# Eight-core chain of expert mixture, state-space scan, attention and recurrence: nine blocks fused into two, rotary tables scaled on other engines

## The diff under test

- The eight blocks behind the opening become one. The three `layer_norm_phase` blocks are replaced by `norm_front`, which the later stages used already; every stage now gets a step (a semaphore and its counts) of the stage before it to wait on, in two halves of 256 tokens.
- The mixture's sum `X + result`, its `xh` and `xl` are written in halves; its `xh` waits for the halves of the norm, and its first one or two weight chunks are rounded (`begin`) before `xh` (in the second mixture before the norm). The state-space layer's first two input projections run half by half. The filler products at the end of a mixture go from 3 to 1.
- The rotary tables have a buffer outside the experts' space for layer 0; it is loaded behind the state-space layers. ScalarE scales it at the end of the second mixture, and GpSimd scales layer 1's behind its last rotation of layer 0. VectorE scales none.
- In an attention layer the first value product moves to another PSUM bank and no longer waits for XN; at the end of the gated MLP of layer 0 `multiply(5)` comes ahead of `shift_new(0)`.

```diff
@@ -280,21 +224,16 @@
         high = pr.step("hidden_high", CHUNKS - PLAIN)
         low = pr.step("hidden_low", CHUNKS - PLAIN)
         down = pr.step("down", CHUNKS)
-        added = pr.step("added", 1)
+        added = pr.step("added", 2)
+        half = [slice(s * T // 2, (s + 1) * T // 2) for s in range(2)]
         routed = [0]
         steps = moe_schedule()[FIRST_STEPS:]
 
         def set_of(j):
             return (j - SHARED) // SET_CHUNKS
 
-        with nc.Block() as block:
...
@@ -334,8 +273,10 @@
                     dve.tensor_tensor(wgl[:, q % GATE_RING, :], raw[:, q, 0:2 * P], wgh[:, q % GATE_RING, :].bitcast(F32),
                                       ALU.subtract).then_inc(w_low.sem, 1)
 
-                dve.wait_ge(parts.sem, parts.at(1))
-                dve.tensor_tensor(xl[:, :], XN[:, :], xh[:, :].bitcast(F32), ALU.subtract).then_inc(parts_low.sem, 1)
+                for s in range(2):
+                    dve.wait_ge(parts.sem, parts.at(s + 1))
+                    dve.tensor_tensor(xl[:, half[s]], XN[:, half[s]], xh[:, half[s]].bitcast(F32),
+                                      ALU.subtract).then_inc(parts_low.sem, 1)
...
@@ -450,11 +392,11 @@
 
                     dve.wait_ge(pr.mask_in, 16)
                     dve.tensor_copy(pr.mask[:, :], pr.ffn_raw[:, 0:T])
-                dve.wait_ge(down.sem, down.at(CHUNKS))
-                dve.tensor_tensor(X[:, :], X[:, :], ps[:, OUT, :], ALU.add).then_inc(added.sem, 1)
-
-            @block.tensor
-            def _(pe):
+                for s in range(2):
+                    dve.wait_ge(down.sem, down.at(CHUNKS))
+                    dve.tensor_tensor(X[:, half[s]], X[:, half[s]], ps[:, OUT, half[s]], ALU.add).then_inc(added.sem, 1)
+
+            def tensor(pe):
                 def gates(q):
                     s, k = q % GATE_RING, q % 2
                     if q < POOL_LOWS:
...
@@ -499,14 +441,15 @@
                 def routing_logits():
                     pe.wait_ge(pr.gate_in, 48)
                     for t in range(NT):
+                        pe.wait_ge(ready.sem, ready.at(2 * t // NT + 1))
                         last = pe.matmul(ps[:, TURN, t * E:(t + 1) * E], lhsT=XN[:, t * P:(t + 1) * P], rhs=pr.gate_w[:, :],
                                          start=True, stop=True)
                     last.then_inc(logits.sem, 1)
-                    pe.wait_ge(parts.sem, parts.at(1))
+                    pe.wait_ge(parts.sem, parts.at(2))
 
...
@@ -547,18 +490,21 @@
                 plain_down_product(CHUNKS - 2)
                 down_product(CHUNKS - LAG)
                 plain_down_product(CHUNKS - 1)
-                keep_busy(pr, pe, 2, 3)
-
-            @block.scalar
-            def _(act):
-                def high_part(q):
-                    for g, (lo, hi) in enumerate(GROUPS):
-                        if q == lo:
-                            act.wait_ge(pr.loaded[g], 16)
-                    if q >= GATE_RING:
-                        act.wait_ge(gate_up.sem, gate_up.at(q + 1 - GATE_RING))
-                    act.activation(wgh[:, q % GATE_RING, :], raw[:, q, 0:2 * P], ACT.Copy).then_inc(w_high.sem, 1)
-
+                keep_busy(pr, pe, 2, 1)
+
+            def high_part(act, q):
+                for g, (lo, hi) in enumerate(GROUPS):
+                    if q == lo:
+                        act.wait_ge(pr.loaded[g], 16)
+                if q >= GATE_RING:
+                    act.wait_ge(gate_up.sem, gate_up.at(q + 1 - GATE_RING))
+                act.activation(wgh[:, q % GATE_RING, :], raw[:, q, 0:2 * P], ACT.Copy).then_inc(w_high.sem, 1)
+
+            def begin(act):
+                for q in range(begun):
+                    high_part(act, q)
+
+            def scalar(act):
                 def silu_gate(q):
                     act.wait_ge(gate_up.sem, gate_up.at(q + 1))
                     if q >= 2:
@@ -581,44 +527,46 @@
                     act.activation(score[:, :, :].rearrange("p t e -> p (t e)"), ps[:, TURN, 0:NT * E],
                                    ACT.Sigmoid).then_inc(scored.sem, 1)
...
 
-                act.activation(xh[:, :], XN[:, :], ACT.Copy).then_inc(parts.sem, 1)
-                high_part(0)
+                for s in range(2):
+                    act.wait_ge(ready.sem, ready.at(s + 1))
+                    act.activation(xh[:, half[s]], XN[:, half[s]], ACT.Copy).then_inc(parts.sem, 1)
                 scores()
-                high_part(1)
+                if begun < 2:
+                    high_part(act, 1)
...
@@ -641,14 +589,15 @@
                             down_high(j)
                             hidden_high(j)
                     if q is not None and q + AHEAD < CHUNKS:
-                        high_part(q + AHEAD)
+                        high_part(act, q + AHEAD)
                     if first is not None and q in FIRST_SPLIT:
                         first.high(act, (FIRST_SPLIT.index(q),))
 
                 act.preload_act_table_set(LOG_EXP)
-
...
@@ -859,8 +808,13 @@
                     pe.matmul(ps[:, c, :], lhsT=in_w[:, c * P:(c + 1) * P], rhs=XN[:, :], start=True,
                               stop=True).then_inc(xz.sem, 1)
 
-                for c in range(HALF):
-                    in_project(c)
+                for s in range(PIECES):
+                    pe.wait_ge(ready.sem, ready.at(s + 1))
+                    for c in range(HALF):
+                        last = pe.matmul(ps[:, c, piece[s]], lhsT=in_w[:, c * P:(c + 1) * P], rhs=XN[:, piece[s]],
+                                         start=True, stop=True)
+                        if s == PIECES - 1:
+                            last.then_inc(xz.sem, 1)
 
...
@@ -1457,13 +1409,34 @@
         self.w_low = pr.step("f_first_low", len(FFN_PIECES))
         self.next_high = pr.step("f_next_high", len(FFN_PIECES))
         self.next_split = pr.step("f_next_low", len(FFN_PIECES))
+        self.scaled = []
+        for layer in range(2):
+            self.scaled.append(pr.step("f_rot_scaled", 4))
+            self.scaled[layer].end()
 
     def load(self, sp):
+        load_ffn(self.pr, sp, self.ffn)
         self.load_tables(sp, 0)
 
     def load_tables(self, sp, layer):
         pr = self.pr
-        sp.dma_start(pr.rot[:, layer, :, :].rearrange("p c t -> p (c t)"), pr.tables).then_inc(pr.tables_in[layer], 16)
+        sp.dma_start(pr.rot[layer][:, :, :].rearrange("p c t -> p (c t)"), pr.tables).then_inc(pr.tables_in[layer], 16)
+
+    def scale_on_act(self, act):
+
+        pr, part = self.pr, ffn_weights(self.pr, 0)[1]
+        act.wait_ge(pr.tables_in[0], 16)
+        act.wait_ge(pr.vec_in, 32)
+        for k, name in ((2, "ks"), (3, "ks"), (0, "qs"), (1, "qs")):
+            act.activation(pr.rot[0][:, k, :], pr.rot[0][:, k, :], ACT.Copy, scale=part(name)).then_inc(self.scaled[0].sem, 1)
+
+    def scale_on_pool(self, pool):
+
+        pr, part = self.pr, ffn_weights(self.pr, 1)[1]
+        pool.wait_ge(pr.tables_in[1], 16)
+        for k, name in ((2, "ks"), (3, "ks"), (0, "qs"), (1, "qs")):
+            pool.tensor_scalar(pr.rot[1][:, k, :], pr.rot[1][:, k, :], part(name), None,
+                               ALU.mult).then_inc(self.scaled[1].sem, 1)
 
     def load_next(self, sp):
...
@@ -1548,12 +1511,12 @@
         engine.memset(self.kf[:, :, NT * WIN:(NT + 1) * WIN], 0.0).then_inc(self.padded.sem, 1)
 
 
-def norm_front(pr, buf, src, ready, shift, first=None):
-
-    ps, XN, XS = pr.psum, pr.XN, buf.XS
+def norm_front(pr, src, ready, sq, rs, shifted_rows=None, first=None, meanwhile=None):
+
...
@@ -1593,6 +1556,8 @@
             scale(dve, s)
 
     def vector(dve):
+        if meanwhile is not None:
+            meanwhile(pr, dve)
         if first is not None:
             first.low(dve, (0, 1, 2))
         for s in range(HALVES):
...
@@ -1820,12 +1785,12 @@
 
                 def values(j):
 
-                    if j == 0:
+                    if j == 1:
                         pe.wait_ge(entry.kept.sem, entry.kept.at(HALVES))
-                        if split is not None:
-                            pe.wait_ge(split.w_low.sem, split.w_low.at(3))
+                    if j == 0 and split is not None:
+                        pe.wait_ge(split.w_low.sem, split.w_low.at(3))
                     c = slice(j * P, (j + 1) * P)
-                    three_passes(pe, ps[:, j, :], (hTh[:, c], hTl[:, c]), both("wv"), True, True).then_inc(vp.sem, 1)
+                    three_passes(pe, ps[:, VALUE[j], :], (hTh[:, c], hTl[:, c]), both("wv"), True, True).then_inc(vp.sem, 1)
 
                 def scores(p):
...
@@ -2244,6 +2209,8 @@
                 rotate(3, 1)
                 keys(3)
                 rotate(3, 0)
+                if split is not None:
+                    split.scale_on_pool(pool)
                 half_sum()
                 low_part(0)
...
@@ -2255,15 +2222,8 @@
 
 
                     u = unit(p, isk)
-                    if first and p == 0:
-
```

(113 more changed lines are left out.)

66 lines of the change are left out of this document (29 added, 37 removed).

## What the kernel has to compute

```python
def _mlp(x, gw, uw, dw):
    return jax.nn.silu(x @ gw.T) * (x @ uw.T) @ dw.T
# 1, 3  mixture of experts: x = x + shared_mlp(norm(x)) + sum of 64 small experts, 8 chosen
#       per token by sigmoid scores, 4 of 8 groups kept first
# 2     two state-space layers between them: in_proj, 4-tap convolution, silu, softplus,
#       a scan over time with 16 states for each of 256 channels, out_proj, layer norm
# 4, 6  "ffn": two layers each of local attention (8 heads, window 64) and a gated MLP
def rotary_xpos(q, k):
    ...
    q = q * cos * scale + rotate_half(q) * sin * scale
    k = k * cos / scale + rotate_half(k) * sin / scale
def _layer(x, wqkv, qs, ksc, wo, lg, lb, w1, b1, w2, b2):
    h = shift_token(x)
    q, k, v = jnp.split(h @ wqkv, 3, axis=-1)
    q = l2norm(q) * qs
    k = l2norm(k) * ksc
    q, k = rotary_xpos(q, k)
    o = local_attention(q, k, v)
    x = x + o @ wo
    h = shift_token(x)
    ...
    x = x + h @ w2 + b2
# 5     gated recurrence: h = a * h + b * v over time, output projection
```

## Baseline

| | us |
|---|---|
| median of 3 runs | 636.56 (634.55 to 636.75) |
| the profiled execution, its own time | 635.07 |
| its span on the slowest core | 633.1 |
| spans of the 8 cores | 627.5 to 633.1 |
| TensorE busy (91% of the span) | 576.3 |
| VectorE busy (80%) | 504.8 |
| ScalarE busy (68%) | 431.6 |
| GpSimd busy (57%) | 362.3 |

### One profiled run, no edit

One profiled execution on the slowest core, in us unless ns is written; L12 is line 12 of the kernel. 1 busy time (PEld: TensorE's weight loads), 2 busy tenths in 40 slices (PEclk: granted clock), 3 DMA queues, 4 the chain that ended last, 5 costly groups with the idle time before them and its releaser, 6 DMA issues. The chain is left out here.

```text
span 633.1 us, 9879 instructions; the slowest of 8 cores (627.5 to 633.1 us)
## 1 busy us (share of the span) xinstructions
PE 576.3 (91%) x3158; PEld 369.1 (58%) x3158; DVE 504.8 (80%) x814; ACT 431.6 (68%) x1051; POOL 362.3 (57%) x328
## 2 busy tenths in 40 slices
PE   7999999999899988988999997889779979898888
PEld 4677778533334333446777884567457746676566
DVE  2899888689996899759988978877796457867875
ACT  5657777587645866275778873788477766775786
POOL 1679999349962799237799991621341305303613
PEclk9999999999999999999999999989898999898999
DMA  7960000100000000020000002460230003201400
GB/s 197 300 222 1 1 2 0 47 1 1 1 0 0 1 1 0 1 84 2 2 1 1 1 2 83 143 203 5 67 120 8 2 0 118 75 2 47 130 19 17
DMA packets 11666, 30.10 MB, mean 48 GB/s; under 512 B 2528, under 2 KB 3296, under 8 KB 10208
## 3 DMA queue, kind: packets, MB, share of 16 engines
q1 hardware_dynamic: 11472, 29.42, 14.9%
q10 hardware_dynamic: 144, 0.07, 0.1%
HBM read 17.15 MB, written 0.26 MB: 28 GB/s over the span
## 5 line engine op out<-in xcount | busy, mean ns | idle before, releaser
L668 POOL TENSOR_TENSOR hlm<-hm,hhm 128x512 fp32r<-128x512 f32 x88 | 120.6, 1373 | 9.1 <-ACT hhm L577 8.4
L566 ACT ACTIVATE sgm<-banks 128x512 f32<-128x512 f32 x92 | 54.9, 596 | 39.5 <-PE banks L471 39.0
L467 PE MATMUL banks<-xhm,wghm 128*128 128x512 f32 x184 | 75.1, 408 | 6.6 <-DVE gum L321 3.5
L1164 POOL TENSOR_TENSOR dBu_mamba<-dtu_mamba,Bs_mamba 128x1024 f32<-128x1024 f32 x30 | 70.1, 2353 | 6.3 <-ACT Bs_mamba L1001 3.1
L471 PE MATMUL banks<-xlm,wghm 128*128 128x512 f32 x184 | 73.5, 400 | 0.0
L468 PE MATMUL banks<-xhm,wglm 128*128 128x512 f32 x184 | 73.3, 398 | 0.0
L1208 DVE TENSOR_TENSOR_SCAN hs_mamba<-banks,dBu_mamba 128x1024 f32<-128x1024 f32 x32 | 72.2, 2277 | 0.2
L321 DVE TENSOR_TENSOR gum<-banks,sgm 128x512 f32<-128x512 f32 x88 | 60.2, 685 | 15.1 <-ACT sgm L566 14.4
L329 DVE TENSOR_TENSOR hm<-banks,gum 128x512 f32<-128x512 f32 x88 | 59.2, 680 | 6.5 <-POOL hlm L668 4.9
L906 PE MATMUL banks<-ffn_raw,ident 128*128 128x512 f32 x128 | 62.9, 617 | 1.0 <-DVE ffn_raw L1222 1.0
L2073 ACT ACTIVATE Pr<-banks,nb,cq 128x128 f32<-128x128 f32 x128 | 56.9, 470 | 10.1 <-DVE nb L2314 10.0
(11 more groups left out here) (271 smaller groups left out, 1433.8 us busy)
## 6 DMA issues: line engine op xcount, KB each, us to landing
rot_c<-rot_b SPq DMA_DIRECT2D x64, 128.0 KB, 2.1
expert_raw<-in_experts SPq DMA_DIRECT2D x7, 1152.0 KB, 14.7
V<-V SPq DMA_DIRECT2D x28, 128.0 KB, 2.3
ffn_raw<-in_ffn SPq DMA_DIRECT2D x2, 1301.0 KB, 7.9
rot<-in_consts SPq DMA_DIRECT2D x2, 1024.0 KB, 8.8
mamba_w<-in_mamba SPq DMA_DIRECT2D x2, 696.0 KB, 14.7
ffn_vec<-in_ffn SPq DMA_DIRECT2D x2, 389.5 KB, 22.8
expert_raw<-in_experts SPq DMA_DIRECT2D x2, 192.0 KB, 4.5
```

What stands on the lines that cost most here:

```text
L467: pe.matmul(ps[:, bank, :], lhsT=wgh[:, s, at:at + P], rhs=xh[:, :], start=True, stop=False)
L566: act.activation(sg[:, q % 2, :], ps[:, 2 + q % 2, :], ACT.Silu).then_inc(silu.sem, 1)
L668: pool.tensor_tensor(hl[:, j % RING, :], h[:, j % HRING, :], hh[:, j % RING, :].bitcast(F32), ALU.subtract).then_inc(low.sem, 1)
L1164: pool.tensor_tensor(dBu[:, slot, :, :], dtu[:, :, :], Bs[:, slot, :].unsqueeze(1).to_broadcast([P, HALF, T]), ALU.mult).then_inc(driven.s ...
```

## Expected

The prediction took a dependency chain through short operations, not a full engine, to set the time where the change acts. Its terms summed to 9.8 us, kept as 9.3: 636.6 - 9.3 = 627.3 us, range 623.0 to 631.5.

## On the chip

The kernel now needs 2.3% less time.

The changed kernel takes 621.37 us (median of 4 runs, 621.07 to 622.1), the kernel before 636.65 in the same comparison. The ratio is 0.9768, with a 95% interval of 0.9746 to 0.9791: 15.3 us, or 2.3%, faster. In a second comparison it was 621.05 us against 635.01, a ratio of 0.9778 (0.9756 to 0.9799). Executions, and single cores of a profiled one, in which a die ran at a lower clock over a long stretch are left out of what follows.

A forecast was written before the change was run, and what follows sets the result against it.

The forecast's parts named there:

- Hand-overs: Mixtures and state-space layers: earlier starts save 1.6 us (first mixture), 1.4, 0.5 and 0.5 (second), 1.3 and 0.5 (state-space).
- Scaling of the rotary tables: Attention layers: VectorE's table scaling lies on the chain; some overlaps the wait for squares, so 3.0 of some 4.2 us return.
- End of the gated MLP: End of layer 0: one shift of two 0.49 us operations gives way to a multiply, twice, saving 1.0 us.
- The clock as the danger: Fewer fillers behind mixtures and tighter waits lower TensorE's granted clock; with about 12 us given back, 639 us; slower chance 0.03.
- The margin: Whole sum: 9.8 us cut to 9.3, since a later start of one operand may hide part of it.

## Review

### Why the prediction had the direction and missed the size

Main cause of the gain, in numbers: a chain that passes through short operations on several engines was shortened at many places. By the times between the same instructions of both kernels, at the median of the eight cores, about 5.3 us came at the hand-overs ahead of the attention layers. By undoing the other parts one at a time, 3.4 us came from taking eight scalings off VectorE, with TensorE's clock held, and 2.9 us from the new order at the end of layer 0 and its value product. These are 11.6 of the 15.3 us. The forecast was short in two steps: it sized the new order at 1.0 us, and it put what the change does to TensorE's clock at nothing in its sum.

- **Hand-overs.** The forecast took 5.8 us (1.6 at the first mixture, 1.3 and 0.5 at the state-space layers, 1.9 at the second mixture, 0.5 behind it). Measured at the median core: 0.86, 0.91, 0.92 and 1.67 us, and 0.94 us from the second mixture's scores to the attention layers (2.01 less 1.07 for the scaling): 5.3 us. The sum of this step held, while single places were off by up to half. With all hand-overs over the whole 512 tokens, but blocks joined, the kernel took 625.01 us, 3.6 to 4.0 us more than changed; with the block ends put back and the halves kept it took 627.33 us, 6.0 to 6.3 us more. The two depend on each other: behind a block end the first tap starts 7.3 us after the mixture's sum, against 6.5 us before the change and 5.6 us after it, as it waits 1.58 us for half projections where it waited 1.14 us for whole ones.

- **Scaling of the rotary tables.** The forecast counted 3.0 of 4.2 us, the rest overlapping with the wait for squares. The 4.2 us are right, though not as "about the same pair" twice: in layer 1 of the kernel before both pairs are short.

```profile
448.01 0.88 DVE L2264 TENSOR_SCALAR rot<-rot,ffn_vec 128x512 f32<-128x512 f32 x2
450.73 0.87 DVE L2264 TENSOR_SCALAR rot<-rot,ffn_vec 128x512 f32<-128x512 f32 x2
```

With the scaling on VectorE again the kernel took 628.3 us, some 7.1 us more. The overlap was mis-sized only a little: with the clock kept up by filler products the scaling still costs 3.4 us of stage time. The larger term that the sum left out is the clock. On VectorE the scaling left TensorE busy for 1.84 of 3 us at the start of attention layer 1, and in the next 6 us the granted clock was 0.72 and 0.71. With seven filler products in such idle time TensorE was busy for 2.73 us, the clock stayed at 1.00, and the time fell from 628.3 to 625.28 us although VectorE's work was the same. The Trainium skill puts the price of such time, in "TensorE: Matmul & The Clock Gate", section "Terms", at the throttled time x (1 - K/N), with K of N clock pulses let through, which at half rate is one half. From the 3.4 us that the cores spent longer at the lower level (17.1 against 13.7 at the median) that is an estimate of 1.7 us, and the stages moved by 1.7 us at the median core, so the traces agree here; in the first mixture of the kernel before, as told below, such a stretch cost less. The rest of the 2.6 to 3.0 us lies on the slowest cores.

- **End of the gated MLP.** The forecast counted the order as one shift, 0.5 us for each use of layer 0, 1.0 us in all, and gave nothing for the value product. That term was mis-sized. The first shift is two operations of 0.49 us, and ahead of them VectorE stood idle for 0.78 us, waiting for a product that the last multiply does not need. In the trace the path from the last multiply but one to the next layer's first projection shrank from 5.03 to 3.94 us, and the value product lost a wait of 0.41 us. With both undone the kernel took 624.96 us, 3.6 to 3.9 us more; 2.9 us of it lie in those stages.

- **The clock as the danger.** The forecast named as its strongest opposite that fewer filler products and tighter waits would bring the granted clock down, with 12 us lost. The reverse came. Before, the clock stood at its lower level for 6.8 to 23.9 us on a core, 17.1 at the median; after, for 10.2 to 13.7, with 13.7 at the median. Not every shortening of the chain does this: with the block ends or the old order of layer 0 put back the median stayed at 13.7 us, and only the scaling on VectorE (17.1) and the whole hand-overs (15.4) raised it. One stretch of the lower level can be priced in the first mixture of the kernel before: 106.4 us on the three cores whose clock fell there (0.63 of full speed between 13 and 16 us on the slowest), 105.2 to 105.3 us on the other five, so 1.1 us for a stretch of 3.4 us.

- **The margin.** From a sum of 9.8 us the forecast took 0.5 us off for what might hide. Nothing was seen to hide: the first mixture took 105.27 us before and 105.23 after, so its earlier start comes out at its end in full.

What is left of the 15.3 us, some 3.7, is not in the stage medians. Part of it is that the slowest core sets the time. In the middle execution of all those counted here, the slowest core's span fell from 633.6 to 619.6 us, by 14.0, and the median core's from 630.9 to 618.9, by 12.0. The slowest cores had spent 20.3 us at the lower clock level before and 14.6 after; at 1.1 us for 3.4 us, or at half of the time, that is an estimate of 1.8 to 2.9 us. Another part is scatter between comparisons: the kernel before took 636.65 us in the first and 635.01 in the second, where the gain was 14.0 us.

Open: why the clock fell in the first mixture on only three cores of the kernel before. It did so in no kernel of this study that rounds a chunk ahead of `xh`, not even with the block ends put back, but no run undid that rounding alone, and none put the two filler products behind a mixture back. How much of the 3.7 us is the clock, and how much the late start of some cores (8.5 us to the first scores on the slowest, against 7.3 at the median), is also not separated. Nor do the prices of undone parts add up: by stages the scaling, its clock included, costs 5.0 us and the order 2.9, while the attention layers and the step ahead of them gained 6.5 us in all.

### What to carry to other kernels

Where a chain through several engines sets the time, count an operation taken off its busiest engine nearly in full (here 3.4 of 4.2 us), with the idle wait in front of it, and ask which operation in the order is really needed next. Then look at what the change does to TensorE's idle time: a sparse stretch can be paid twice, once in the wait and once in the lower clock of the products behind it, and a few filler products in that gap show in one run how much of a cost is clock. Join blocks and halve the hand-overs together; behind block ends the halves gave nothing here.

### What the runs showed of the hardware

- Idle gaps of TensorE of 0.41 and 1.16 us among its products, with 1.84 us busy in 3, were followed by the clock's lower level; with the gaps filled (2.73 of 3 us) it did not come. With 1.85 us busy in 3 at the like place in the layer before, the same core kept its clock, so such a stretch does not always end in the lower level.
- A VectorE `tensor_scalar` over 128x512 that takes 0.47 us took 1.14 us where a subtraction of 1.59 us on GpSimd ran beside it for its first 0.84 us. The answer for that line of the kernel with VectorE's scaling back, on core 0 (ns min/median/max):

```profile
L2226 DVE TENSOR_SCALAR rot<-rot,ffn_vec x8: 472/480/1137, 383.0 to 442.8; 128x512 f32<-128x512 f32 x8
```

The Trainium skill says in "GPSIMD Engine Reference", section "Specifications", that GpSimd shares its SBUF interfaces with VectorE, with contention for VectorE's two-port modes or two SBUF inputs. This row agrees with the sharing; the trace does not name the mode in which VectorE ran.
